# A recommender's pair products, rewritten: nine looked-up features, products of 104 stationary columns, pairs through DRAM

**Trace summary.** How to read it: one execution, slowest core, us unless ns; L and a number is a source line. 1 busy time by engine, 2 the same in 40 slices (tenths; PEclk the granted TensorE clock), 3 DMA queues, 4 the chain that set the end, 5 groups by cost and what they waited for, 6 DMA issues and landing times.

```text
span 455.7 us, 8419 instructions
## 1 busy us (share of the span) xinstructions
PE 365.2 (80%) x2752; PEld 339.2 (74%) x2752; DVE 235.5 (52%) x694; ACT 282.7 (62%) x690; POOL 314.7 (69%) x333
## 2 busy tenths in 40 slices
PE   0537569779899989987898969996998979777947
PEld 0536469779788878977897959886896969677836
DVE  2627666539553865385545744383636734142332
ACT  1422507586776787577568657676568756785742
POOL 6777777577777777777777777777777777773020
PEclk9966959989999999999899989998899989998979
DMA  6993323123322332133212422133223322221000
GB/s 130 233 243 91 73 71 92 47 61 100 77 65 54 95 89 69 52 94 93 66 49 69 105 63 60 53 96 84 66 54 81 82 53 54 56 58 30 1 10 2
DMA packets 24795, 34.44 MB, mean 76 GB/s; under 512 B 10262, under 2 KB 18638, under 8 KB 24764
## 3 DMA queue, kind: packets, MB, share of 16 engines
q0 software_dynamic: 10400, 21.03, 19.3%
q1 hardware_dynamic: 14364, 13.02, 10.6%
HBM read 33.15 MB, written 0.01 MB: 73 GB/s over the span
## 4 chain that ended last, share of the span: by engine, by line
PE 41%; ACT 18%; POOL 17%; issue 10%; SPq 7%; DMA 4%; DVE 2%; ACTq 0%; POOLq 0%; DVEq 0%
POOL rows L499 17%; PE look_ps L543 14%; PE gram_ps L567 11%; ACT gram L675 11%; PE turn_ps L527 6%; ACT xt L700 4%; PE shared_ps L575 3%; PE shared_ps L576 3%; PE shared_ps L577 3%; DMA rows<-in_tbl,idx 2%; SPq L419 1%; SPq L438 1%; DMA ids_b<-in_ids_t 1%; SPq L436 1%; SPq L370 1%
## 5 line engine op out<-in xcount | busy, mean ns | idle before, releaser
L499 POOL DMA_INDIRECT rows<-in_tbl,idx x320 | 311.2, 972 | 102.6 <-issue 101.7
L820 DVE TENSOR_SCALAR masks<-ids_b,row_no 125x256 fp32r<-125x256 int32 x400 | 125.1, 375 | 85.6 <-PE look_ps L543 73.6
L675 ACT COPY gram<-gram_ps 26x104 f32<-26x104 f32 x384 | 128.1, 334 | 38.9 <-PE gram_ps L567 34.1
L543 PE MATMUL look_ps<-masks,table_hi 125*128 125x256 f32 x400 | 119.3, 327 | 38.3 <-DVE table_lo L806 26.1
L567 PE MATMUL gram_ps<-xt 128*128 128x104 f32 x1024 | 122.9, 275 | 3.8 <-ACT gram L675 1.9
L567 PEld LDWEIGHTS gram_ps<-xt 128*128 128x128 f32 x1024 | 119.0, 193 | 5.8 <-ACT gram L675 3.0
L543 PEld LDWEIGHTS look_ps<-masks,table_hi 125*128 125x128 f32 x400 | 85.6, 214 | 45.2 <-issue 24.5
L543 PE MATMUL look_ps<-masks,table_lo 125*128 125x256 f32 x400 | 110.9, 306 | 0.0
L543 PEld LDWEIGHTS look_ps<-masks,table_lo 125*128 125x128 f32 x400 | 86.2, 215 | 0.0
L527 PE MATMUL turn_ps<-ident,rows 128*128 128x128 f32 x304 | 53.2, 302 | 34.8 <-ACT xt L700 22.6
L700 ACT COPY xt<-turn_ps 128x256 f32<-128x256 f32 (+1 forms) x106 | 58.7, 614 | 34.7 <-PE turn_ps L527 33.4
(11 more groups left out here) (40 smaller groups left out, 226.2 us busy)
## 6 DMA issues: line engine op xcount, KB each, us to landing
ids_b<-in_ids_t SPq DMA_DIRECT2D x48, 125.0 KB
rows<-in_tbl,idx POOLq DMA_INDIRECT x320, 2.5
xt<-in_tbl SPq DMA_DIRECT2D x5, 448.0 KB
dense_x<-in_dense_t SPq DMA_DIRECT2D x8, 128.0 KB, 2.4
gram<-in_w1z SPq DMA_DIRECT2D x1, 768.0 KB, 16.5
xt<-in_tbl SPq DMA_DIRECT2D x1, 560.0 KB
gram<-in_W_top SPq DMA_DIRECT2D x1, 512.0 KB, 18.0
xt<-in_tbl SPq DMA_DIRECT2D x5, 52.0 KB
```

The source lines that it names most:

```text
L499: pool.indirect_dma_start(rows[:, k % 2, slot, :], None, tables[f], bass.IndirectOffsetOnAxis(ap=idx[:, k, f:f + 1], axis=0),).then_inc(s_ ...
L543: last = nc.tensor.matmul(look_ps[:, 0:HS], (table_hi, table_lo)[part][:, table_at[f] + e * PART[f] + k, :], masks[:, e, k, :], start=firs ...
L675: last = copy(gram[to:to + NF, :, samples].rearrange("p g s -> p s g"), gram_ps[p0:p0 + NF, r % 2, :, at:at + GG])
L820: last = nc.vector.tensor_scalar(masks[:, e, k, :], ids_b[:, slot, :], row_no[:, row_kind[LOOKED[f]], at:at + 1], None, ALU.is_equal)
```

**Starting point.**

| | before |
|---|---|
| median of 3 runs | 459.46 us (457.61 to 459.69) |
| the profiled execution | 457.47 us |
| its span | 455.7 us |
| mean granted clock of TensorE | 0.932 of full speed |
| busy: PE, PEld, DVE, ACT, POOL | 365.2, 339.2, 235.5, 282.7, 314.7 us |
| busy from 60 to 200 us: PE, DVE, ACT, POOL | 125.0, 81.0, 97.0, 103.5 us of 140 |
| granted clock from 60 to 200 us | 0.95 |
| span in 40 slices, PE | `0537569779899989987898969996998979777947` |
| span in 40 slices, POOL | `6777777577777777777777777777777777773020` |

**Computes.**

```python
e = jnp.stack([tbl_0[ids[:, 0]], tbl_1[ids[:, 1]], ..., tbl_25[ids[:, 25]]], axis=1)      # 2048 x 26 x 128
combined = jnp.concatenate([e, r_dense_x[:, None, :]], axis=1)                          # 2048 x 27 x 128
interact = jnp.einsum('bfd,bgd->bfg', combined, combined)
z = interact[:, _TRIU_I, _TRIU_J]                                                       # 2048 x 351
h = jnp.concatenate([z, r_dense_x], axis=1)                                             # 2048 x 479
h = jnp.maximum(h @ W_top1 + b_top1, 0.0)                                               # 512
h = jnp.maximum(h @ W_top2 + b_top2, 0.0)                                               # 256
y = h @ W_top3                                                                          # 1
```

**Patch.** The kernel is rewritten. Nine features are looked up and 17 gathered, in batches of up to four with a ring of six batches. The order of steps is made by functions without a loop on the device, for the 16 tiles. `xt` has three tiles instead of four and holds for each group of four samples the 27 vectors with the four samples innermost, so that the stationary operand of a product has 104 columns instead of 128. ScalarE copies the whole of a round (104 partitions x 832 elements) from PSUM in one instruction, the unwanted blocks too; VectorE copies none. After each tile SyncE stores the wanted blocks to DRAM with four DMAs and, some steps later, loads them from there into `pairs` with nine DMAs, in place of the copies and the DMAs within SBUF; for the last tile GpSimd's queue takes its share. What ScalarE copies of a look-up goes in two instructions instead of one. The weights arrive in `xt` and two of the tables' landing places are in `gram`. The three layers are computed as before.

The core of the diff, with the lines that set the order and the sizes, the DMAs of the pairs, and the steps of TensorE and ScalarE:

```diff
-TILES = 4
-CS = TILES * P
-CHUNKS = B // CS
-HALF = TILES // 2
+TILES = B // P
+HALF = 2
+HALVES = TILES // HALF
+Q = 4
+COLS = Q * NF
...
-LOOKED = {2: 8, 5: 8, 8: 8, 10: 8, 23: 8, 1: 10}
+LOOKED = {2: 8, 5: 8, 8: 8, 10: 8, 23: 8, 1: 10, 7: 10, 9: 10, 13: 10}
...
-TURNS = [(11, 12, 13, 14), (15, 16, 17, 18), (19, 20, 21, 22), (3, 4, 6, 7), (0, 9, 24, 25)]
+BATCHES = [(0, 3, 6), (12, 15, 18, 21), (16, 19, 22, 25), (11, 14, 17, 20), (4, 24)]
+NB = len(BATCHES)
+RING = 6
+DEEP = max(len(b) for b in BATCHES)
...
+BANDS = list(range(NF, 0, -KZ))
+LAST_SP, LAST_POOL = BANDS[0::2], BANDS[1::2]
+ASIDE_SP, ASIDE_POOL = (0, 1), (2, 3)
...
-STEPS = [
-    "T0 L0 C0 T1 L1 C1 T2 L2 C2 T3 L3 T4 L4 S3 L5 G0 L6 G1 L7 G2 G3".split(),
-    "T0 L0 T1 L1 T2 L2 T3 T4 L3 S0 S1 S2 G0 G1 E0 E1 E2 E3 G2 E4 E5 G3 E6".split(),
-]
+def first_steps():
+    turns = iter([("T", 0, b) for b in range(NB)])
+    for n in range(2 * NL):
+        yield ("L", *divmod(n, 2))
+        if n >= 7 and n % 2 == 1:
+            step = next(turns, None)
+            if step:
+                yield step
+    yield from turns
+def half_steps(h):
+    a, b = HALF * h, HALF * h + 1
+    looks = iter([("L", (h + 1) * NL + n // 2, n % 2) for n in range(2 * NL)] if h + 1 < HALVES else [])
+    def look():
+        return [s for s in [next(looks, None)] if s]
+    if h > 0:
+        for t in range(KZ):
+            yield "S", h - 1, t
+    for r in range(ROUNDS):
+        yield "G", a, r
+        if h > 0:
+            yield "E", h - 1, r
+    for i in range(NB):
+        yield "T", b, i
+        if i < USES - L20:
+            if h > 0:
+                yield "E", h - 1, L20 + i
+            yield from look()
+    yield "S", h, KZ
+    for r in range(ROUNDS):
+        yield "G", b, r
+        yield from look()
+    if h + 1 < HALVES:
+        rest = list(looks)
+        for step in rest[:-NB]:
+            yield step
+        for i, step in enumerate(rest[-NB:]):
+            yield "T", b + 1, i
+            yield step
+def steps():
+    yield from first_steps()
+    for h in range(HALVES):
+        yield from half_steps(h)
+    for t in range(KZ):
+        yield "S", HALVES - 1, t
+    for u in range(USES):
+        yield "E", HALVES - 1, u
...
-        rows = sb("rows", [P, 2, NG, D])
-        xt = sb("xt", [P, TILES, P, QUAD])
-        gram = sb("gram", [P, GG, HS])
+        rows = sb("rows", [P, RING, DEEP, D])
+        xt = sb("xt", [P, SLOTS, GROUPS, NV, Q])
+        gram = sb("gram", [P, COLS, GROUPS])
+        products = nc.dram_tensor("products", (2, NF, Q, NF, GROUPS), F32, kind="Internal").ap()
...
+        pairs = sb("pairs", [P, HALF * Q, KZ, GROUPS])
...
+        arriving = [x[0:LP, i * room:(i + 1) * room] for x in (early, late) for i in range(2)]
...
+        def open_aside(eng, t):
+            eng.wait_ge(s_gram_taken, (t + 1) * ROUNDS)
+            if t >= 2:
+                eng.wait_ge(s_pairs, (t - 1) * (16 * len(BANDS)))
+        def put_aside(eng, t, qs, done):
+            for q in qs:
+                eng.dma_start(products[t % 2, :, q, :, :],
+                              gram[q:COLS:Q, q * NF:(q + 1) * NF, :]).then_inc(done, 16)
+        def open_pairs(eng, t):
+            if t < TILES - 1:
+                eng.wait_ge(s_aside, (t + 1) * (16 * Q))
+            else:
+                eng.wait_ge(s_aside, t * (16 * Q) + 16 * len(ASIDE_SP))
+                eng.wait_ge(s_aside_pool, 16 * len(ASIDE_POOL))
+            if t < 2:
+                eng.wait_ge(s_no_pairs, 1)
+            if t >= HALF:
+                eng.wait_ge(s_split, (t // HALF - 1) * SPLITS + K1)
+            eng.sem_inc(s_load_open, 1)
+        def lay_out_pairs(eng, t, tops, done):
+            at = t % HALF * Q
+            for top in tops:
+                z, n = PLACE[top][1], min(KZ, top)
+                eng.dma_start(pairs[z:z + top, at:at + Q, KZ - n:KZ, :],
+                              products[t % 2, 0:top, :, top - n:top, :]).then_inc(done, 16)
...
+            def turn(t, b):
+                m = batch_no(t, b)
+                pe.wait_ge(s_rows[m % RING], rows_value(m))
+                if m > 0:
+                    pe.wait_ge(s_xt, m)
+                for j in range(len(BATCHES[b])):
+                    last = nc.tensor.transpose(turn_ps[:, j * P:(j + 1) * P], rows[:, m % RING, j, :], ident[:])
+                last.then_inc(s_turned, 1)
...
+            def tile_products(t, r):
+                if r == 0:
+                    pe.wait_ge(s_xt, (t + 1) * NB)
+                    pe.wait_ge(s_look_taken, (t // HALF + 1) * NL)
+                n = t * ROUNDS + r
+                if n >= 2:
+                    pe.wait_ge(s_gram_taken, n - 1)
                 for j in range(ROUND):
+                    four = xt[:, t % SLOTS, r * ROUND + j, :, :]
+                    last = nc.tensor.matmul(gram_ps[0:COLS, n % 2, j, 0:COLS],
+                                            four[:, 0:NF, :].rearrange("p f q -> p (f q)"),
+                                            four[:, 1:NV, :].rearrange("p f q -> p (f q)"), start=True, stop=True)
+                last.then_inc(s_gram, 1)
...
+            def take_batch(t, b):
+                m = batch_no(t, b)
+                act.wait_ge(s_turned, m + 1)
+                if t % HALF == 0 and b == NB - 1:
+                    h = t // HALF
+                    act.wait_ge(s_dense, (h + 1) * 16)
+                    for k in range(HALF):
+                        last = nc.scalar.copy(xt[:, (t + k) % SLOTS, :, NF, :],
+                                              dense_x[:, k * P:(k + 1) * P].rearrange("p (g q) -> p g q", q=Q))
+                    last.then_inc(s_dense_in, 1)
+                fs = BATCHES[b]
+                step = fs[1] - fs[0]
+                nc.scalar.copy(xt[:, t % SLOTS, :, fs[0]:fs[-1] + 1:step, :].rearrange("p g f q -> p f g q"),
+                               turn_ps[:, 0:len(fs) * P].rearrange("p (f g q) -> p f g q", f=len(fs), q=Q)).then_inc(s_xt, 1)
+            def take_lookup(v):
+                f, h = LF[v % NL], v // NL
+                if v == NL:
+                    act.wait_ge(s_w_lo, 3)
+                act.wait_ge(s_look, v + 1)
+                for k in range(HALF):
+                    last = nc.scalar.copy(xt[:, (h * HALF + k) % SLOTS, :, f, :],
+                                          look_ps[:, k * P:(k + 1) * P].rearrange("p (g q) -> p g q", q=Q))
+                last.then_inc(s_look_taken, 1)
+            def take_round(t, r):
+                if r == 0 and t > 0:
+                    act.wait_ge(s_aside, t * (16 * Q))
+                elif r == 0:
+                    act.wait_ge(s_table_lo, NL)
+                n = t * ROUNDS + r
+                act.wait_ge(s_gram, n + 1)
+                nc.scalar.copy(gram[0:COLS, :, r * ROUND:(r + 1) * ROUND].rearrange("p (q j) g -> p q j g", q=Q),
+                               gram_ps[0:COLS, n % 2, :, 0:COLS].rearrange("p g (j q) -> p q j g", q=Q)).then_inc(s_gram_taken, 1)
```

More of the change, by code:

```diff
@@ L59 @@
 PARTS = max(PART.values())
-TURNS = [(11, 12, 13, 14), (15, 16, 17, 18), (19, 20, 21, 22), (3, 4, 6, 7), (0, 9, 24, 25)]
[L62 to L72, removed]
-IDS = 3
-PAIRS_STEP = 3
+LOOKS = HALVES * NL
+IDS = 3
+LATE_TABLES = NL // 4 * 4
+BATCHES = [(0, 3, 6), (12, 15, 18, 21), (16, 19, 22, 25), (11, 14, 17, 20), (4, 24)]
[5 more added lines that the diff above has]
+ASIDE_SP, ASIDE_POOL = (0, 1), (2, 3)
 L20 = N1
@@ L101 @@
-assert 2 * NL % IDS == 0 and len(FIRST_STEPS) == 2 * NL + BATCHES
-assert N2 == 2 and NV <= QUAD and D == P and LP * max(LOOKED.values()) == 1250
-assert sorted(ROWS + LF) == list(range(NF)) and TILES == 4 and USES == 7 and 2 * PARTS == 10
-def places():
[L108 to L114, removed]
+assert sorted([f for b in BATCHES for f in b] + LF) == list(range(NF))
@@ L115, in places @@
+assert LP * max(LOOKED.values()) == 1250 and N2 == 2 and D == P and len(BANDS) == 9
+def places():
+    place, z = {}, 0
+    for top in BANDS:
+        for j in range(top, max(top - KZ, 0), -1):
+            place[j] = (KZ - 1 - (top - j), z)
+        z += top
+    assert z <= P and len(place) == NF
     return place
 PLACE = places()
[L121 to L130, removed]
@@ L133, in in_first @@
[L133 to L162, removed]
-        else:
-            yield kind, n, 0
@@ L256, in build @@
         s_ident = sem("s_ident")
-        s_pads = sem("s_pads")
         s_no_pairs = sem("s_no_pairs")
-        s_turned = [sem(f"s_turned{s}") for s in range(2)]
+        s_turned = sem("s_turned")
         s_xt = sem("s_xt")
@@ L262, in build @@
         s_look_taken = sem("s_look_taken")
[L263 to L269, removed]
+        s_gram = sem("s_gram")
+        s_gram_taken = sem("s_gram_taken")
+        s_aside = sem("s_aside")
+        s_aside_pool = sem("s_aside_pool")
+        s_pairs = sem("s_pairs")
         s_pairs_pool = sem("s_pairs_pool")
+        s_shared = sem("s_shared")
+        s_taken = sem("s_taken")
```

(224 more changed lines are left out.)

400 lines of the change are left out of this document (140 added, 260 removed).

**After the run.** The edit cost 12.0% of the run time.

The rewritten kernel took 515.2 us (median of 4 runs, 509.9 to 517.3) where the kernel before took 459.6 us (457.6 to 460.9): a ratio of 1.120, with a 95% interval of 1.110 to 1.130. It is slower, where 443 us was forecast.

The account below looks back on a forecast made before the run. TensorE was taken to bound the kernel after a VectorE-bound start: 52 us start + 396 us for eight halves of 49.5 us - 21 us of overlapping work + 16 us tail = 443 us, range 420 to 470 us.

Parts of the forecast that it names:

- GpSimd leaves the path: Before the tail: 272 gathers instead of 320 take about 346 us, so GpSimd no longer sets the end.
- ScalarE doesn't bind: ScalarE swaps 128 us of 26-partition copies for 64 copies of 104 partitions, perhaps 1 us each, and doesn't limit the kernel.
- TensorE's work for a half, 45 us, and 49.5 us with clock and waits: Per 256 samples: look-up 19, products 12, transposes 4, layers 10 us; plus 2.5 us lower clock and 2 us waits.
- the 2 us set aside for waits in each half: Allowance for TensorE's waits, 2 us on top of 45 us of work for each 256 samples.
- 2.5 us for the lower clock: Allowance for stretches where TensorE runs at the lower clock, 2.5 us for each 256 samples.
- The start, 52 us: Beginning bound by VectorE: some 39 us of masks and table subtractions for nine features after 13 us of loading.
- The tail: End of the kernel: two DMA hops instead of one, given 16 us beyond the layers already counted.
- The strongest way to slower: Back-to-back look-ups paced by one PSUM bank and two mask buffers: 3 to 4 us more each half, 472 us; slower 0.24.

**Why the prediction was wrong.**

**The main cause.** The rewritten kernel is 55.6 us slower mostly because of the order in which SyncE issues its DMAs. It issues nine loads of pairs in one piece, 7 us long, twice for every two tiles, and before each piece it waits for a tile's last copies and issues four stores to DRAM in 3.2 us. The loads of the looked-up features' indices come behind both. VectorE waited 51.8 us for indices (22.0 us of it, 7 waits of 19, for loads issued right behind stores), TensorE waited 33.7 us for masks, and TensorE's clock between 100 and 380 us averaged 0.92 of its full rate. With only these loads issued by ScalarE instead, the kernel took 470.4 us, the clock was 1.00, and the distance from one half (two tiles, 256 samples) to the next fell from 56.4 to 49.8 us: 44.8 of the 55.6 us. With everything left on SyncE and an index load issued after each three loads of pairs, as the kernel before had done it, the kernel took 475.5 us. That edit also moved index loads ahead of the stores, and what each part is worth was not run. The other 10.8 us of the slowdown are not in the pace, which is 49.8 us for a half against 50.2 us before. Of the spans' 12.1 us some 2.7 us are a later first product (70.8 us against 68.1 us) and 4.5 us a longer end behind the last copy out of PSUM (27.6 us against 23.1 us); the rest, about 5 us, was not traced. The Trainium skill, "DMA: Bandwidth & Descriptors", section "Issuing engines are not separate DMA queues", says that starting DMAs on several engines only saves the time that it takes a sequencer to start them, which it calls usually small. These runs agree that a second queue mattered little (39.7 of 44.8 us came back without one), but the time to start was not small here: 6.97 us for nine loads of pairs, 0.77 us each.

**GpSimd leaves the path: right.** With 272 gathers of 979 ns it waited 120.5 us for TensorE.

**ScalarE doesn't bind: right.** A whole round takes 853 ns, where I took 1 us; the copies of rounds fell from 128 us to 54.6 us.

**TensorE's work for a half, 45 us, and 49.5 us with clock and waits: right as a sum of work, wrong as the pace of this kernel.** The prices held: matmuls of 256 columns 0.12 us apart, and a round of eight products on 104 stationary columns in 1.40 us, 0.088 us a record where 0.09 us was estimated (before it was 1.71 us and 0.107 us). Once the index loads were out of the way a half took 49.8 us. The step that failed is the 2 us set aside for waits in each half. TensorE's idle time was 6.9 us for each half, and its work took 49.5 us at a mean clock of 0.92, against 46.7 us at 1.00 with the index loads moved: 2.8 us more, where the forecast had 2.5 us for the lower clock in all. I priced every engine by its busy time and never priced SyncE, which has none in the profile: two groups of nine issues at 0.77 us in each half, the store of the scores ahead of the first and a wait for the stores to DRAM ahead of the second. The old code issued three DMAs of pairs and then an index load; the new one issues all nine at once, behind those waits. This cost 45 us of the 72 us between forecast and measurement; the start, 18 us late, is most of the rest.

**The start, 52 us: wrong.** The first product came at 70.1 us. The forecast added up VectorE's work for nine features (39 us, with ten masks for each; five of the nine have eight, which makes it 36 us) as if it ran without a stop. In the program's order VectorE makes the second masks of a feature only after TensorE's look-up of the one before has ended, and its table only after that, so each of the first features took 6.2 us. With the table's subtraction moved ahead of the masks the first product came at 58.1 us and the kernel took 506.3 us, 8.9 us less; what remains above 52 us stands behind tables that land in four places, 6.7 and 8.1 us each in the chain, though no run took that wait away. With both mends, the index loads issued by ScalarE and the table's subtraction moved ahead, the kernel took 455.9 us, 13 us above the forecast. 5 us of it is the start (first product at 56.9 us), 2.6 us are eight halves of 49.8 us instead of 49.5 us, and 1.8 us lie outside the span that the forecast's terms were read from (454.0 of 455.8 us); the last 3.5 us were not traced. Compared with the kernel before (first product at 68.1 us) the start is no loss: it explains the forecast's error, and not the slowdown.

**The tail: right.** From the last copy out of PSUM to the end it is 26.6 us, as the 16 us beyond the layers and their 10 us say. Before it was 23.1 us, without the hop through DRAM.

**The strongest way to slower: named the right stage and the wrong cause.** It was look-ups paced by two buffers of masks and one PSUM bank, at 3 to 4 us more in each half. With both mends TensorE waited 1.9 us for masks and 9.1 us for ScalarE's copies out of that bank between 100 and 380 us, together 2.0 us for each half. That is what the forecast had set aside for waits. In the rewritten kernel the masks were late because their input was.

**Why the rewrite would be only level even without the fault.** With index loads and table order both mended it took 455.9 us, 0.993 of the kernel before (0.988 to 0.997). The 48 gathers that are gone had cost 61 us of GpSimd (972 ns each and about 0.3 us of issue between them), but the pace passed from GpSimd, which before waited for hardly any other engine, to TensorE at nearly the same length: a half took about 50.2 us before (distance between copies of scores, 193.6 to 394.4 us over four) and 49.8 us after, with TensorE busy 94% of it. Nor is TensorE the only limit there. With 384 of its matmuls left out on top of both mends the time fell by only 2.6 us, and with 192 masks left out too by 13.4 us. There VectorE waited 34.0 us for index loads, one of them 6.3 us long; whether more than three buffers would help was not run. How much nine looked-up features cost against six, with everything else alike, was not run and stays open.

**What to carry to other kernels.**

A DMA-issuing engine is a worker with a queue in program order. Add up its issues and its waits for each stage as for any other engine, above all when a change puts a long run of small DMAs, or a wait for another engine, ahead of a load that something waits for, and put urgent loads between them. When an engine's work in a start-up is summed, first lay out the hand-overs in program order: the sum holds only where nobody waits for the other side.

**What the runs showed of the hardware that was not expected.**

In this kernel waits of 2 to 4 us on TensorE cost about three quarters as much again through the clock as they cost in idle time. Against the kernel with the index loads issued by ScalarE, 3.8 us more idle time in a half went with 2.8 us more time for the same matmuls, at a mean granted clock of 0.92 against 1.00. In the rewritten kernel, after the 3.9 us of idle time at 216 us, the matmuls started 0.12 us apart, but from 221.1 to 223.4 us they were 0.21 us apart, which is the lower of the clock's two levels (1.2 instead of 2.4 GHz); they were back at 0.12 us from 224.6 us.

The time of a product fell about as the columns of its stationary operand. With 104 moving columns in both, a round of 16 records took 1.71 us (0.107 us each) with 128 stationary columns and 1.40 us (0.088 us) with 104, both read from its start to that of the next matmul of the layers: a ratio of 0.82, where the columns have 0.81. Two rounds in a row took 3.56 us before (0.111 us a record), four in a row 5.89 us in the kernel with both mends (0.092 us). The rewrite also lays out the moving columns in another order, and no run tells the two apart.
